# Padding slots that gather rows of their own, and low one-hots built on two engines, in an attention and mixture-of-experts kernel

### What is the reference?

```python
xf = x.reshape(T, D)                      # 2048 tokens, D = 256
shared = silu(xf @ Ws_up) @ Ws_down
aff = xf @ centroids.T                    # 64 experts
_, idx = top_k(aff + expert_biases, 8)
w = sigmoid(take_along_axis(aff, idx))
w = w / (sum(w) + 1e-8)
cw = zeros((T, E)).at[arange(T)[:, None], idx].add(w)
h = silu(einsum('td,edf->etf', xf, W_up))
y = einsum('etf,efd->etd', h, W_down)
routed = einsum('etd,te->td', y, cw)
return shared + routed
```

### What was edited?

The token numbers of unowned slots become the slot's own number modulo 2048: an iota over all slots, cut with a mask, is added to the PSUM tile at the end, and the high one-hot carries the token number minus that value in place of the token number. Six of the eight low one-hots of each tile are built by ScalarE, as Abs(count - lo) and then Relu(1 - that), the second over all six at once; VectorE keeps two of them and all high ones. TensorE waits for ScalarE's part too.

```diff
--- before.py
+++ after.py
@@ -652,6 +652,7 @@
     X, ident, XN = keep["X"], keep["ident"], keep["XN"]
     slot_u, token_u, expert_i = keep["slot_u"], keep["token_u"], keep["expert_i"]
     wdown = keep["wdown"]
+    BY_ACT = 6
     with ExitStack() as ctx:
         sb, psum, sem = make_tools(nc, ctx)
         cent = sb("r_cent", [E, D])
@@ -665,6 +666,10 @@
         count = sb("r_count", [P, ROWS], F16)
         token_i = sb("r_token_i", [P, T], I32)
         token = sb("r_token", [P, T])
+        home_i = sb("r_home_i", [P, ROWS], I32)
+        home = sb("r_home", [P, ROWS])
+        own_i = sb("r_own_i", [P, T, TOP], I32)
+        own = sb("r_own", [P, T, TOP])
         start_i = sb("r_start_i", [P, 2], I32)
         start = sb("r_start", [P, 2])
         half = sb("r_half", [P, TB])
@@ -693,6 +698,8 @@
         hi_i = sb("r_hi_i", [P, T, TOP], I32)
         lo = sb("r_lo", [P, T, TOP])
         hi = sb("r_hi", [P, T, TOP])
+        nlo = sb("r_nlo", [P, T, TOP])
+        away = sb("r_away", [P, 2, BY_ACT, P], F16)
         hot_lo = sb("r_hot_lo", [P, 2, TOP, P], F16)
         hot_hi = sb("r_hot_hi", [P, 2, TOP, ROWS], F16)
         owner = sb("r_owner", [P, 2])
@@ -713,7 +720,7 @@
             seen_set seen_copied stat_done mom_done var_done rstd_done xn_done s_xn0 s_xn1 xT_ready xT_done aff_ready aff_done biased_done
             best_done rest_done took_done seen_done rank_ready rank_done kept_done sigk_done s_weight up1_done
             h_ready h_done y_ready x_done tot_ready tot_done tot_up tot_pad size_done upto_done offset_done
-            place_done slot_up slot_done slot_int split_done split_f sig_done wsum_done wrec_done weight_done
+            home_i_set home_cut home_set own_cut own_set away_done nlo_done away_set lo_act place_done slot_up slot_done slot_int split_done split_f sig_done wsum_done wrec_done weight_done
             lo_hot hi_hot id_ready0 id_ready1 id_done owned owner_ready owner_done owner_int dve_apart pool_apart act_apart""".split()
         m = {n: sem("r_" + n) for n in names}
         s_xn = [m["s_xn0"], m["s_xn1"]]
@@ -760,6 +767,7 @@
             nc.gpsimd.iota(token_i[:], pattern=[[P, T]], base=0, channel_multiplier=1).then_inc(m["iotas"], 1)
             nc.gpsimd.iota(start_i[:], pattern=[[P * P, 2]], base=0, channel_multiplier=P).then_inc(m["iotas"], 1)
             pool.wait_ge(m["iotas"], 3)
+            nc.gpsimd.iota(home_i[:], pattern=[[P, ROWS]], base=0, channel_multiplier=1).then_inc(m["home_i_set"], 1)
             nc.gpsimd.tensor_copy(count[:], count_i[:]).then_inc(m["iotas_f"], 1)
             nc.gpsimd.tensor_copy(token[:], token_i[:]).then_inc(m["iotas_f"], 1)
             nc.gpsimd.tensor_copy(start[:], start_i[:]).then_inc(m["iotas_f"], 1)
@@ -800,6 +808,28 @@
             places(B - 1)
             act.wait_ge(m["aff_done"], B)
             nc.scalar.activation(sig[:], aff[:], ACT.Sigmoid).then_inc(m["sig_done"], 1)
+
+            def distance(t):
+                for j in range(BY_ACT):
+                    ins = nc.scalar.activation(away[:, t % 2, j, :], count[:, 0:P], ACT.Abs, bias=nlo[:, t, j:j + 1])
+                ins.then_inc(m["away_set"], 1)
+
+            def one_hot(t):
+                if t >= 2:
+                    act.wait_ge(id_ready[t % 2], t // 2)
+                wait_alone(act, m["away_set"], t + 1, m["act_apart"])
+                nc.scalar.activation(hot_lo[:, t % 2, 0:BY_ACT, :], away[:, t % 2], ACT.Relu, bias=one[:, 0:1], scale=-1.0).then_inc(m["lo_act"], 1)
+
+            act.wait_ge(m["const_set"], 3)
+            act.wait_ge(m["iotas_f"], 3)
+            act.wait_ge(m["nlo_done"], 1)
+            distance(0)
+            for t in range(T):
+                if t + 1 < T:
+                    if t >= 1:
+                        act.wait_ge(m["lo_act"], t)
+                    distance(t + 1)
+                one_hot(t)
 
         @block.tensor
         def _(pe):
@@ -871,6 +901,7 @@
 
             def tile(t, k, first, last):
                 pe.wait_ge(m["lo_hot"], t + 1)
+                pe.wait_ge(m["lo_act"], t + 1)
                 pe.wait_ge(m["hi_hot"], t + 1)
                 for j in range(TOP):
                     ins = nc.tensor.matmul(ps_id[:], hot_lo[:, k, j, :], hot_hi[:, k, j, :], start=(first and j == 0),
@@ -960,6 +991,10 @@
             step(B - 1, 1, left=0)
 
 
+            dve.wait_ge(m["home_i_set"], 1)
+            nc.vector.tensor_scalar(home_i[:], home_i[:], T * P - 1, None, ALU.bitwise_and).then_inc(m["home_cut"], 1)
+            dve.wait_ge(m["home_cut"], 1)
+            nc.vector.tensor_copy(home[:], home_i[:]).then_inc(m["home_set"], 1)
             dve.wait_ge(m["sig_done"], 1)
             nc.vector.tensor_tensor(sig[:], sig[:], took[:], ALU.mult).then_inc(m["sigk_done"], 1)
             dve.wait_ge(m["tot_ready"], 1)
@@ -1000,23 +1035,30 @@
             dve.wait_ge(m["owner_done"], 1)
             nc.vector.tensor_copy(expert_i[:], owner_row[:].rearrange("o j p -> o (j p)")).then_inc(m["owner_int"], 1)
             dve.wait_ge(m["slot_int"], 2)
+            nc.vector.tensor_scalar(own_i[:], lo_i[:], T * P - 1, None, ALU.bitwise_and).then_inc(m["own_cut"], 1)
             nc.vector.tensor_scalar(hi_i[:], lo_i[:], 7, None, ALU.logical_shift_right).then_inc(m["split_done"], 1)
             dve.wait_ge(m["split_done"], 1)
             nc.vector.tensor_scalar(lo_i[:], lo_i[:], P - 1, None, ALU.bitwise_and).then_inc(m["split_done"], 1)
             dve.wait_ge(m["split_done"], 2)
             nc.vector.tensor_copy(lo[:], lo_i[:]).then_inc(m["split_f"], 1)
             nc.vector.tensor_copy(hi[:], hi_i[:]).then_inc(m["split_f"], 1)
+            dve.wait_ge(m["own_cut"], 1)
+            nc.vector.tensor_copy(own[:], own_i[:]).then_inc(m["own_set"], 1)
+            dve.wait_ge(m["own_set"], 1)
+            nc.vector.tensor_tensor(own[:], token[:].unsqueeze(2).broadcast_to([P, T, TOP]), own[:], ALU.subtract).then_inc(m["away_done"], 1)
+            dve.wait_ge(m["away_done"], 1)
             dve.wait_ge(m["split_f"], 2)
+            nc.vector.tensor_scalar(nlo[:], lo[:], -1.0, None, ALU.mult).then_inc(m["nlo_done"], 1)
             for t in range(T):
                 k = t % 2
                 if t >= 2:
 
                     wait_alone(dve, id_ready[k], t // 2, m["dve_apart"])
-                for j in range(TOP):
+                for j in range(BY_ACT, TOP):
                     ins = nc.vector.tensor_scalar(hot_lo[:, k, j, :], count[:, 0:P], lo[:, t, j:j + 1], None, ALU.is_equal)
                 ins.then_inc(m["lo_hot"], 1)
                 for j in range(TOP):
-                    ins = nc.vector.tensor_scalar(hot_hi[:, k, j, :], count[:], hi[:, t, j:j + 1], token[:, t:t + 1], ALU.is_equal, ALU.mult)
+                    ins = nc.vector.tensor_scalar(hot_hi[:, k, j, :], count[:], hi[:, t, j:j + 1], own[:, t, j:j + 1], ALU.is_equal, ALU.mult)
                 ins.then_inc(m["hi_hot"], 1)
                 if t == 0:
                     dve.wait_ge(m["sigk_done"], 1)
@@ -1032,7 +1074,7 @@
                     nc.vector.tensor_tensor(sig[:], sig[:], wrec[:].unsqueeze(2).broadcast_to([P, T, E]), ALU.mult).then_inc(m["weight_done"], 1)
             for k in range(2):
                 dve.wait_ge(id_ready[k], T // 2)
-            nc.vector.tensor_copy(token_u[:], ps_id[:]).then_inc(m["id_done"], 1)
+            nc.vector.tensor_tensor(token_u[:], ps_id[:], home[:], ALU.add).then_inc(m["id_done"], 1)
 
 
 def experts(nc, a, keep):
```

### Where does the old version spend its time?

How to read it: one execution, slowest core, us unless ns; L and a number is a source line. 1 busy time by engine, 2 the same in 40 slices (tenths; PEclk the granted TensorE clock), 3 DMA queues, 4 the chain that set the end, 5 groups by cost and what they waited for, 6 DMA issues and landing times. The chain is left out here.

```text
span 1070.0 us, 18547 instructions
## 1 busy us (share of the span) xinstructions
PE 740.9 (69%) x4973; PEld 548.8 (51%) x4978; DVE 676.3 (63%) x2415; ACT 466.7 (44%) x1221; POOL 530.6 (50%) x528
## 2 busy tenths in 40 slices
PE   4898898888864724399999997654565466635726
PEld 3565566565543513288888786544543344424213
DVE  3667776777574889655655665244657776672674
ACT  2766666666651210044344343211354544435664
POOL 2445655565563100277777777604867777400004
PEclk9999898889896955599999999977768778886877
DMA  9111011100003710078778879977522333100002
GB/s 250 51 50 51 6 46 49 49 0 2 1 2 118 229 59 20 25 195 238 232 227 240 233 230 182 123 142 224 162 84 84 94 94 90 54 1 0 0 0 79
DMA packets 88007, 107.41 MB, mean 100 GB/s; under 512 B 14416, under 2 KB 77328, under 8 KB 87952
## 3 DMA queue, kind: packets, MB, share of 16 engines
q0 software_dynamic: 15360, 48.25, 19.3%
q1 hardware_dynamic: 72592, 58.50, 17.6%
HBM read 76.84 MB, written 29.88 MB: 100 GB/s over the span
## 5 line engine op out<-in xcount | busy, mean ns | idle before, releaser
L1082 POOL DMA_INDIRECT e_xg<-normed_rows,e_ids x192 | 183.8, 957 | 62.7 <-issue 52.7
L221 POOL TENSOR_TENSOR a_prob<-a_prob,a_rtot 128x1024 f32<-128x1024 f32 x64 | 121.1, 1893 | 133.6 <-DVE a_rtot L554 133.6
L1665 POOL DMA_INDIRECT c_yg<-expert_rows,slot_u x128 | 129.6, 1013 | 37.6 <-issue 37.6
L1193 DVE TENSOR_SCALAR e_y<-e_ps_y,e_weight 128x256 f32<-128x256 f32 x192 | 83.1, 479 | 81.5 <-PE e_ps_y L1157 50.2
L293 ACT ACTIVATE a_prob<-a_prob,a_ntop 128x256 f32<-128x256 f32 x256 | 126.4, 497 | 16.9 <-DVE a_ntop L550 16.9
L1146 PE MATMUL e_ps_h<-e_xgT,e_wsel 128*128 128x128 f32 x768 | 99.8, 285 | 23.8 <-DVE e_wsel L1178 15.8
L1146 PEld LDWEIGHTS e_ps_h<-e_xgT,e_wsel 128*128 128x128 f32 x768 | 92.6, 197 | 39.8 <-issue 22.0
L1113 ACT ACTIVATE e_hT<-e_ps_h 128x256 f32<-128x256 f32 x96 | 36.8, 383 | 141.6 <-PE e_ps_h L1146 141.6
L1108 ACT ACTIVATE e_xgT<-e_ps_x 128x512 f32<-128x512 f32 x96 | 52.3, 595 | 102.2 <-PE e_ps_x L1134 100.4
L546 DVE CUSTOM_DVE_ANT_0 a_prob<-a_ps_s,a_mbias 128x256 f32<-128x256 f32 x256 | 92.8, 418 | 4.4 <-PE a_ps_s L412 2.8
L1157 PE MATMUL e_ps_y<-wdown,e_hT 128*128 x384 | 93.0, 386 | 0.0
(11 more groups left out here) (280 smaller groups left out, 1470.7 us busy)
## 6 DMA issues: line engine op xcount, KB each, us to landing
expert_rows<-e_y SPq DMA_DIRECT2D x48, 512.0 KB
wup<-in_L_ffn_W_up_dram SPq DMA_DIRECT2D x16, 512.0 KB, 5.3
wdown<-in_L_ffn_W_down_dram SPq DMA_DIRECT2D x4, 2048.0 KB, 8.8
e_xg<-normed_rows,e_ids POOLq DMA_INDIRECT x192, 3.8
a_ctxb<-in_ctx_dram SPq DMA_DIRECT2D x8, 256.0 KB
normed_rows<-r_xn SPq DMA_DIRECT2D x8, 256.0 KB, 2.6
c_ctxb<-in_ctx_dram SPq DMA_DIRECT2D x2, 1024.0 KB, 7.2
c_yg<-expert_rows,slot_u POOLq DMA_INDIRECT x128, 2.8
```

The costliest lines, as they stand in the source:

```text
L221: nc.gpsimd.tensor_tensor(prob[:, i % 4], prob[:, i % 4], r, ALU.mult).then_inc(normed, 1)
L1082: nc.gpsimd.indirect_dma_start(xg[:, k, j, :], None, XN, bass.IndirectOffsetOnAxis(ap=ids[:, half, k * U + j:k * U + j + 1], axis=0)).then ...
L1193: ins = nc.vector.tensor_scalar(y[:, k % 2, 2 * p + i, :], ps_y[2 * (k % 2) + p][:, i, :], weight[:, k, 2 * p + i:2 * p + i + 1], None, AL ...
L1665: nc.gpsimd.indirect_dma_start(yg[:, k, t, j, :], None, Y, bass.IndirectOffsetOnAxis(ap=slot_u[:, b * TB + t, j:j + 1], axis=0)).then_inc( ...
```

### What were the times without the change?

| what | value |
|---|---|
| median time, 3 runs | 1073.0 us (1071.23 to 1077.7) |
| the profiled execution | 1072.16 us, span 1070.0 us |
| mean granted TensorE clock | 0.844 of full speed |
| busy: PE, DVE, ACT, POOL | 740.9, 676.3, 466.7, 530.6 us |
| one-hot loop of `route` | about 389.5 to 445 us |
| turns of `experts` | about 447 to 728 us |

### What was predicted before the run?

VectorE was taken to bound the one-hot loop, and TensorE the expert stage except its tail, slowed by gathers sharing row 0. Gains of 14 and 28 summed to 42 us, giving 1031 us, range 1022 to 1045.

### Did it help?

The edit saved 3.3% of the run time.

The changed kernel takes 1039.5 us (median of 4 runs, 1033.4 to 1045.0) against 1075.4 for the kernel before on the same chip (a fourth run, of 1078.2, moved its median from 1073.0): a ratio of 0.9668, 95% interval 0.9602 to 0.9734, or 35.8 us less by the medians. The profiled execution has a span of 1037.7 us against 1070.0, 32.3 less.

What follows compares the result with a forecast made beforehand.

Steps and rivals of the forecast that it cites:

- The place of the tail: Expert stage, last ten turns: gathers return to the earlier pace, 49 us instead of 77.9, taken as 28 us less.
- The shared address: Expert-stage gathers of ownerless blocks: all reading row 0 slows them; if not the cause, only the loop gains, 1059 us.
- The loop: One-hot loop ending routing: VectorE sheds about 1.0 us per tile, 16 over 16 tiles; gain 14 us after added costs.
- The way to a slower kernel: One-hot loop: ScalarE loses 2.5 us per tile more, loop grows 20, no tail gain, 1093 us; over 1% slower 0.02.
- TensorE sets the pace: Expert stage while gathers come in time: TensorE bounds it, 129 matmuls in 20 us, 4.96 us a turn.
- The sum: Whole kernel: loop 14 plus expert-stage tail 28 makes 42 us less, so 1031 us.

### Why was the prediction right, and where a term missed?

**Main cause.** Three quarters of the gain by the traces, five sixths by the times, comes from the row numbers of the slots without an owner. The last blocks of the list hold only such slots. Where all of these read one row, the gathers moved about 90 GB/s, while gathers from many rows moved 130. Two lines of the gather queue of the kernel before show it (packets, MB, share of 16 DMA engines): 500 to 600 us, 130 GB/s, then 680 to 710 us, 91 GB/s.

```profile
q0 software_dynamic: 3795, 12.96, 48.2%
```
```profile
q0 software_dynamic: 798, 2.74, 92.7%
```

The backlog held up stores on the same DMA engines, VectorE waited for the stores, and TensorE for VectorE and for the gathers. These waits in the kernel before (600 to 730 us: total us, times, longest us) put TensorE's at 15.8 + 12.1 = 27.9 us:

```profile
DVE e_y L1193 <- DMA expert_rows<-e_y: 29.7, 3, 16.0
...
PE e_ps_h L1146 <- DVE e_wsel L1178: 15.8, 2, 14.5
...
PE e_ps_x L1134 <- DMA e_xg<-normed_rows,e_ids: 12.1, 7, 3.5
```

In this stretch the granted clock of TensorE was lower too, 0.83 of full speed from 660 to 670 us and from 680 to 690, and 0.50 from 700 to 710; what that alone cost, no run separates. With the row numbers alone changed, the kernel took 1043.9 us against 1075.7, and the last ten of the expert stage's 48 turns (of four blocks each) 49.8 us in place of 77.9; with the loop alone changed it took 1068.7, and those turns 78.9. With every unowned slot reading row 1024 in place of row 0, and all else changed, they took 79.7, and the kernel 1063.5.

**The place of the tail: right.** The prediction read from busy DMA engines that moved half the bytes (120 GB/s at a full share, 236 at 0.78) that the gathers themselves had become slow. It put the tail's gain at 28 us, that is the ten turns at the earlier pace (its own figures, 77.9 less 49, give 29); with the row numbers alone it was 28.1. With the whole change the profile shows 25.6. There TensorE waited 1.99 us for a gather in its last turns, and behind that wait its granted clock was not full (0.83 from 680 to 690 us), so that the next eight output matmuls took 3.09 us in place of 1.89. With the row numbers alone the same wait was 1.43 us and the clock 1.00 (690 to 700 us).

**The shared address: right, and narrower than said.** The prediction had it that reading row 0 from all slots is slow. Two rows already cure it, whether alternating (49.9 us) or in runs of 64 (49.9), and so does a different row for each block (49.8), though all 128 slots of a gather then read it. What is slow is one row under the demand of all gathers under way: 131 GB/s asked, 90 given. With two rows the demand on each is about 65 GB/s, an estimate as half of the 131. With a row for each block it is about a third, also an estimate: with the row numbers alone changed a gather landed 3.4 us after its issue (median, 645 to 680 us) and one was issued every 1.26, so about three were under way. Why a row gives no more than 90, no run here shows.

**The loop: right direction, 14 us forecast, 9.3 measured.** In this loop, which inverts the map of slots at the end of `route`, ScalarE was to take six of the eight low one-hots of each tile and VectorE to go on setting the pace. The term that was too small is ScalarE's time per tile: 1.9 us was forecast, up to 2.5 without overlap, and 2.72 measured, so that ScalarE and not VectorE (2.2 forecast, 2.33 measured) sets the pace. The forecast took its prices from plain copies, 0.28 us at 128 columns and 0.60 at 512. But Abs here has a bias from a tile, a different number in each partition, and takes 0.388 us; Relu of 768 columns, with its bias from a tile too, takes 0.918 where 0.81 was forecast. Back to back, six Abs take 1.86 us in all. A row with such a bias stood in the profile before: the Exp of the first attention took 497 ns at 256 columns, while an eviction of 256 columns without one took 383. That the step was ScalarE's was shown by giving it five one-hots in place of six: the period fell from 2.72 to 2.41 us, and the wait changed to VectorE. So the period fell by 0.50 us where 1.0 had been forecast. The net is nearer to the forecast than 16 times that, 8.0 us: the four operations on the expert weights that VectorE does between the first tiles, 2.8 us in all, lengthened the loop before and now fit beside ScalarE's work, and the added small operations cost 0.7 us where 1 to 2 had been taken off.

The Trainium skill, page "ScalarE: Activation LUTs", section "What ACT_TABLE_LOAD costs", states 280 ns + 0.833 ns a column for an activation with a bias pointer and about 93 ns of overlap between consecutive ones. The trace agrees: an estimate by that page gives 387 ns at 128 columns and 920 at 768, measured are 388 and 918, and the next Abs starts 294 ns after the last (six in 1.86 us), an overlap of 94.

**The way to a slower kernel: did not happen.** The prediction's worst case was 2.5 us lost per tile between ScalarE's two functions. The trace has one table load (1.28 us) ahead of the loop, with the Sigmoid, and none between Abs and Relu, and ScalarE waits for no other engine between its first Abs and its last Relu. The Trainium skill, page "ScalarE: Activation LUTs", section "Table sets: the hidden batching unit", states that cheap functions such as relu and abs are in every set. The trace agrees as far as it goes: both ran behind the Sigmoid's load.

**"TensorE sets the pace": not quite.** The prediction said so of the expert stage while gathers come in time. In that steady part GpSimd is as tight. Its gathers in the kernel after (count, duration min/median/max, first and last start):

```profile
L1124 POOL DMA_INDIRECT e_xg<-normed_rows,e_ids x192: 942/946/1218, 439.5 to 680.5; - x192
```

191 steps in 241.0 us are 1.26 each, 5.05 for the four of a turn, with 0.3 us between them in which GpSimd waits for nothing that the profile shows. TensorE's turns follow at 4.9 to 5.2 us. The sum did not suffer, because it used the measured turn; by this reading a faster matmul would gain little here, which no run tests.

**The sum.** Forecast 14 + 28 = 42 us, 1031; measured 35.8, 1039.5, inside the range of 1022 to 1045. By the traces the terms are 9.3 and 25.6 to 28.1, so most of what is missing is the loop's. Another 2.4 us between 1031 and 1039.5 is the base: the forecast started from 1073.0, and the kernel before took 1075.4 in the runs compared.

### What carries over to other kernels?

When a gather pads its list, do not let every pad entry name the same row: here a second row, or one row per block, already brought the full rate back. The sign in this profile was a full DMA share at falling GB/s (1.00 at 120, where it had been 0.78 at 236). When work is moved to another engine, price it by a row with the same operands (a bias from a tile, not a plain copy), and compare the sum for one tile on both engines before choosing the split; with five low one-hots on ScalarE and three on VectorE the loop took 42.7 us, with six and two 45.7.

### What did the runs show of the hardware that was not expected?

- One row of 1280 bytes, read by all gathers under way, gave 89 to 91 GB/s, with the gathers taking 84 to 93% of the DMA engines' time; gathers from many rows moved 131 in 47%.
- Two neighbouring rows, 1280 bytes apart, are enough to lift that, and a row shared by all 128 slots of one gather costs little: 0.22 us a packet (of about 3.4 KB) against 0.19, where one row for all took 0.51 to 0.53.
- An activation of 128 columns with a bias from a tile takes 388 ns and follows another after 0.29 (six in 1.86 us), where a plain copy of 128 columns, from PSUM, took 0.28.
